# The last chunk's first residual split by PSUM bank and put behind the first h block, with statistics, gates and ups reordered around it

### What is the reference?

```python
attn = softmax(where(tril, einsum('bqd,bkd->bqk', layernorm(x), ctx) * d**-0.5, -inf))
x = x + tanh(g_xattn) * einsum('bqk,bkd->bqd', attn, ctx)
xn = layernorm(x)
h = silu(xn @ wg.T) * (xn @ wu.T)          # weights: integers / 127
x = x + tanh(g_ffn) * (h @ wd.T)
```

### Which lines change?

The residual of chunk 7 is no longer one step ahead of the first h product. It is done by PSUM bank: bank 0 (rows j = 0 of both pairs) after the first h product, bank 1 after the third. Down projection 0 waits for the read of bank 0 alone, through a new semaphore; down projection 3 waits for all of it. The statistics of chunk 2 move forward, one half ahead of the last row maximum and one ahead of the low part of chunk 0; the first half of chunk 3's statistics takes a place between the last reciprocals, and its second half goes behind the bank 1 residual. On TensorE, up 1 and the transposes of chunk 1 go ahead of gate 1, and ScalarE makes the high part of chunk 1 ahead of silu 1 instead of behind it.

```diff
--- before.py
+++ after.py
@@ -127,6 +127,7 @@
         probs_done, rsum_inverted, rrec_done = sem("probs_done"), sem("rsum_inverted"), sem("rrec_done")
         ones_ready = sem("ones_ready")
         pT_in_psum, pT_copied, pv_done, x1_done = sem("pT_in_psum"), sem("pT_copied"), sem("pv_done"), sem("x1_done")
+        last_first_bank_read = sem("last_first_bank_read")
         act_moments2_done = sem("act_moments2_done")
         bn2_done, moments2_done, rstd2_done, x1n_done = sem("bn2_done"), sem("moments2_done"), sem("rstd2_done"), sem("x1n_done")
         shift2_done, x1n_act_done = sem("shift2_done"), sem("x1n_act_done")
@@ -316,7 +317,9 @@
                 else:
                     pe.wait_ge(h_done, n + 1)
                 if k == 0:
-                    if c < 2:
+                    if c == 0:
+                        pe.wait_ge(last_first_bank_read, 1)
+                    elif c == 1:
                         pe.wait_ge(x1_done, CHUNKS)
                     else:
                         pe.wait_ge(y_done, c - 1)
@@ -375,9 +378,9 @@
             values(LAST)
             gate(0)
             up(0)
+            up(1)
+            x1_transposes(1)
             gate(1)
-            x1_transposes(1)
-            up(1)
             gate(2)
             up(2)
             for n in range(3, UNITS):
@@ -480,7 +483,6 @@
                 silu(n)
                 if n == 0:
                     moments2(2)
-                if n == 1:
                     high_part(1)
                 if n >= 1 and is_split(n - 1) and (n % HID != 1 or n // HID == LAST):
                     hidden_high_part(n - 1)
@@ -549,6 +551,15 @@
             def residual1(c):
                 for a in range(2):
                     residual1_of_pair(c, a)
+
+
+            def last_residual1_of_bank(j):
+                dve.wait_ge(rrec_done, CHUNKS)
+                for a in range(2):
+                    op = dve.scalar_tensor_tensor(out=x1[:, LAST, a, :, j], in0=ps_v[LAST % 2][:, j, a * (D + 1):a * (D + 1) + D],
+                                                  scalar=rrec[:, LAST, j, a:a + 1], in1=x_sb[:, LAST, a, :, j],
+                                                  op0=ALU.mult, op1=ALU.add)
+                op.then_inc(last_first_bank_read if j == 0 else x1_done, 1)
 
             def bn_stats2_of_pair(c, a):
                 if a == 0:
@@ -627,6 +638,7 @@
                 if s >= CHUNKS - 3:
                     moments2(s + 3 - CHUNKS)
                 if s == LAST - 1:
+                    bn_stats2_of_pair(2, 0)
                     row_maximum(LAST)
                 elif s >= 2:
                     residual1(s - 2)
@@ -635,24 +647,27 @@
             residual1_of_pair(LAST - 3, 1)
             gated_reciprocal(LAST - 2)
             residual1(LAST - 2)
+            bn_stats2_of_pair(2, 1)
             low_part(0)
             invert_rowsum(LAST - 1)
-            bn_stats2_of_pair(2, 0)
+            bn_stats2_of_pair(3, 0)
             gated_reciprocal(LAST - 1)
             residual1_of_pair(LAST - 1, 0)
             invert_rowsum(LAST)
             residual1_of_pair(LAST - 1, 1)
             gated_reciprocal(LAST)
-            bn_stats2_of_pair(2, 1)
-            residual1(LAST)
             for n in range(UNITS):
                 c, k = n // HID, n % HID
                 up_times(n)
                 if n == 0:
+                    last_residual1_of_bank(0)
                     low_part(1)
+                if n == 2:
+                    last_residual1_of_bank(1)
+                    bn_stats2_of_pair(3, 1)
                 if k == 2 and c >= 1:
                     residual2(c - 1)
-                if k == (0 if c >= 1 else 2) and c + 3 < CHUNKS:
+                if k == 0 and c >= 1 and c + 3 < CHUNKS:
                     bn_stats2(c + 3)
                 if k == 1 and 1 <= c < LAST:
                     low_part(c + 1)
```

### What did one profiled run look like?

One profiled execution on the slowest core, in us unless ns is written; L12 is line 12 of the kernel. 1 busy time (PEld: TensorE's weight loads), 2 busy tenths in 40 slices (PEclk: granted clock), 3 DMA queues, 4 the chain that ended last, 5 costly groups with the idle time before them and its releaser, 6 DMA issues.

```text
span 70.7 us, 1951 instructions
## 1 busy us (share of the span) xinstructions
PE 63.0 (89%) x682; PEld 44.4 (63%) x682; DVE 53.9 (76%) x145; ACT 52.5 (74%) x129; POOL 59.1 (84%) x95
## 2 busy tenths in 40 slices
PE   4999669999997969689989999999999999899940
PEld 4997457766774654426747768659567657547830
DVE  0299562899989899999798598798795693896650
ACT  5103789899987899586799399698798998969000
POOL 5579997989999699698999979979979999669800
DMA  0999999999997100000000400301203003003034
GB/s 3 298 310 358 328 375 361 339 346 358 334 295 197 24 0 9 0 0 0 0 0 0 158 0 0 148 0 49 100 0 144 14 0 148 0 0 148 0 154 143
DMA packets 8408, 9.09 MB, mean 129 GB/s; under 512 B 720, under 2 KB 5456, under 8 KB 8400
## 3 DMA queue, kind: packets, MB, share of 16 engines
q1 hardware_dynamic: 8400, 8.98, 38.8%
HBM read 6.88 MB, written 2.10 MB: 127 GB/s over the span
## 4 chain that ended last, share of the span: by engine, by line
PE 66%; DVE 10%; ACT 8%; POOL 7%; issue 4%; DVEq 0%; ACTq 0%
PE ps_v L333 14%; PE ps_s L243 7%; PE ps_x L213 6%; PE ps_t L228 6%; POOL hT_lo L745 5%; PE ps_s L285 5%; PE ps_s L284 5%; PE ps_v L266 4%; DVE x L543 3%; PE ps_t L280 3%; PE ps_v L284 3%; PE ps_v L285 3%; PE ps_s L252 3%; PE ps_x L284 3%; ACT xcT L400 3%
## 5 line engine op out<-in xcount | busy, mean ns | idle before, releaser
L745 POOL TENSOR_TENSOR hT_lo<-hT,hT_hi 128x512 f16<-128x512 f32 x15 | 17.4, 1160 | 3.0 <-ACT hT_hi L440 2.9
L582 DVE SCALAR_TENSOR_TENSOR hT<-ps_s,act_g 128x512 f32<-128x512 f32 x16 | 10.9, 689 | 5.3 <-ACT act_g L431 5.3
L431 ACT ACTIVATE act_g<-ps_v 128x512 f32<-128x512 f32 x16 | 9.5, 596 | 3.3 <-PE ps_v L285 3.3
L408 ACT ACTIVATE probs<-ps_s,negmax,rstd 128x64 f32<-128x64 f32 x32 | 10.4, 410 | 0.5 <-POOL negmax L705 0.3
L724 POOL TENSOR_SCALAR x1n<-x,negmean,rstd 128x128 f32<-128x128 f32 x22 | 9.7, 452 | 0.2
L440 ACT CAST hT_hi<-hT 128x512 f16<-128x512 f32 x15 | 9.2, 611 | 0.7 <-DVE hT L582 0.7
L333 PE MATMUL ps_v<-wd_half,hT_hi 128*128 128x128 f16 x68 | 9.3, 219 | 0.4 <-POOL hT_lo L745 0.3
L333 PE MATMUL ps_v<-wd_half,hT_lo 128*128 128x128 f16 x68 | 9.3, 219 | 0.0
L284 PE MATMUL ps_s<-x1T_hi,wu 128*128 128x512 f16 x24 | 9.1, 380 | 0.2 <-DVE hT_whole L582 0.2
L543 DVE SCALAR_TENSOR_TENSOR x<-ps_v,rrec,x_sb 128x128 f32<-128x128 f32 x32 | 9.1, 342 | 0.1
L285 PE MATMUL ps_s<-x1T_lo,wu 128*128 128x512 f16 x24 | 9.1, 379 | 0.0
(11 more groups left out here) (86 smaller groups left out, 145.5 us busy)
## 6 DMA issues: line engine op xcount, KB each, us to landing
x_sb<-in_x SPq DMA_DIRECT2D x8, 256.0 KB, 4.2
keys<-in_keysT SPq DMA_DIRECT2D x8, 256.0 KB, 5.3
values_sb<-in_vals SPq DMA_DIRECT2D x8, 256.0 KB, 7.5
out_y<-y SPq DMA_DIRECT2D x7, 256.0 KB, 2.0
out_y<-y SPq DMA_DIRECT2D x2, 128.0 KB, 1.7
wg_int<-in_w_gate SPq DMA_DIRECT2D x1, 192.0 KB, 7.4
wu_int<-in_w_up SPq DMA_DIRECT2D x1, 192.0 KB, 7.1
wd_int<-in_w_down SPq DMA_DIRECT2D x1, 192.0 KB, 6.3
```

Source lines behind the costliest of these rows:

```text
L408: op = act.activation(probs[:, c % 2, t, :], ps_s[c % 2][:, t * S:(t + 1) * S], ACT.Exp, scale=rstd1[:, i:i + 1], bias=negmax[:, c, t:t + 1])
L431: act.activation(act_g[:, n % 3], ps_g[n % 3], ACT.Silu, scale=GATE_SCALE).then_inc(silu_done, 1)
L582: dve.scalar_tensor_tensor(out=hidden(n), in0=ps_u[n % 2][:], scalar=UP_SHIFT, in1=act_g[:, n % 3], op0=ALU.mult, op1=ALU.mult).then_inc(h ...
L745: pool.tensor_tensor(hT_lo[:, m % 6], hidden(n), hT_hi[:, m % 6], ALU.subtract).then_inc(h_lo_done, 1)
```

### How fast was the old version?

| | us |
|---|---|
| median of 3 runs | 72.86 (72.83 to 72.99) |
| profiled execution, its own time | 72.49 |
| its span | 70.7 |
| PE busy | 63.0 (89%) |
| POOL busy | 59.1 (84%) |
| DVE busy | 53.9 (76%) |
| ACT busy | 52.5 (74%) |

### Did it help?

Change in run time: -1.5%.

The first set of runs gave 71.66 us (71.48 to 72.05, four runs) against 72.90 us before: 1.24 us less, ratio 0.9853, interval 0.9812 to 0.9895. A second set of ten on another occasion gave 72.29 us against 72.78 us, ratio 0.9891, interval 0.9843 to 0.9939. Four of those ten executions were in a slower state, which the median counts and the ratio leaves out: without them the median is 71.98 us, and the ratio means 0.79 us less than before (0.44 to 1.15). The runs of the changed kernel spread from 71.41 to 73.08 us; the median of all 14 is 72.05 us. So the change makes the kernel faster, by more than was forecast; how much more, the times alone fix badly.

The account below looks back on a forecast made before the run. TensorE's wait-free stretch from 36.8 us bounds the kernel. First h 1.0 us sooner, less 0.56 us residual, leaves about 0.4 us; with 0.2 us more before the moments, 0.2 to 0.4 remain: 72.86 less 0.33 gives 72.53 us, range 72.2 to 72.95.

Parts of the forecast that it names:

- The first h block, 1.0 us sooner: VectorE: 1.11 us of residual products leave the front of the first h product, less 0.1 us for statistics; about 1.0 us sooner.
- bank 0 residual ahead of the low part: VectorE: half of the last chunk's residual, about 0.56 us, then stands before the low part of chunk 1.
- What bounds the kernel: TensorE runs without a wait from 36.8 us almost to the tail; the change is worth how much sooner that stretch starts.
- the statistics operation at 29.10 us: VectorE: the second statistics operation moves from 29.10 us to ahead of the first low part, still ahead of the first h.
- the statistics in front of the last row maximum: VectorE: a 0.41 us operation replaces 0.32 us of idle time, so the row maximum and all behind come about 0.1 us later.
- 0.4 us for the low part of chunk 1: VectorE: about 0.4 us is left for that low part, gate 3 and the h blocks behind it.
- 0.2 us more ahead of the moments of chunk 3: VectorE: half the residual and one statistics operation (0.56 + 0.41 us) replace two statistics operations, 0.41 us each at most.
- The strongest way to a slower time: Statistics push the first gate back 0.4 us, bank 1's residual delays GpSimd's chain 0.2 us: 73.1 us; slower given 0.18.

### Why was the prediction wrong: the first h block was sized too small, and a wait behind it was put on the wrong engine?

The forecast was 72.53 us (72.2 to 72.95), faster by 0.33 us. The direction was right. The kernel took 71.66 us against 72.90 us, below the range; when it was run again it took 72.29 us against 72.78 us, and the ratio of those runs, 0.9891, means 0.79 us less. In the traces, counted from a point that the change does not reach (the seventh row maximum on VectorE, from which all distances below are taken), TensorE's long stretch starts 0.75 us sooner, more than twice the forecast.

**Main cause.** The low part of chunk 1 on VectorE starts 0.76 us sooner (8.50 us behind the row maximum in place of 9.26). This goes undiminished through the work behind it: h block 1 on VectorE, ScalarE's cast of h block 1, silu 3 and the cast of h block 2, one right behind the other, the moments of chunk 3 (0.75 us sooner), GpSimd's root and low part, and the down product of h block 2 (0.75 us). The low part had been held twice: by VectorE's own backlog, and by its input, the high part of chunk 1 from ScalarE, which ended at 30.91 us (30.34 + 0.57), just ahead of the low part's start at 31.07. Either hold alone is nearly as long as both. In the changed kernel with only the old order of TensorE and ScalarE put back, the first h kept its whole advance of 1.25 us and VectorE then waited 0.56 us for the high part: 0.07 us left of 0.75, 72.59 us. There the hold began on TensorE: gate 1 waited 0.64 us for the residual of chunk 6, and the transposes that the high part needs stood behind it. With only the last residual put back ahead of the first h block, the high part waited for VectorE: 0.10 us left, 72.57 us. The kernel before with the residual by bank and nothing else took 72.83 us against 72.89 us, no gain. The moved statistics are a third part: with them alone put back, 0.28 us are left by the trace, 72.54 us.

**How the forecast's sum missed.** Its three terms, against the trace: first h block 1.0 us sooner, measured 1.27; bank 0 residual ahead of the low part 0.56 us, measured 0.51; and of the 0.44 us left about 0.1 us taken off for the moments of chunk 3, measured nothing. The first makes 0.27 us of the difference between 0.33 and 0.75 us, the other two about 0.05 and 0.1 us.

**What bounds the kernel** (TensorE without a wait from 36.8 us almost to the tail, so the change is worth what it takes off the start of that stretch): right; from there to the end it is 33.9 us in both traces.

**The first h block, 1.0 us sooner: this step failed, in size.** The four residual products gave up 1.03 us of VectorE's row (29.44 to 30.47 us), close to the 1.11 us of the forecast. But the statistics operation at 29.10 us, which moves to a place ahead of the low part of chunk 0, was counted as still in front of the first h block at its full cost. It had taken 0.34 us (29.10 to 29.44 us), and at its new place it filled idle time: VectorE used to wait there for ScalarE's high part of chunk 0, which ended at 26.59 us, and started the low part at 26.61. With the statistics in front, that low part started only 0.11 us later (4.80 to 4.91 us behind the row maximum). And the statistics in front of the last row maximum, counted at 0.1 us, delayed it not at all (1.88 and 1.84 us). An operation's duration, 0.41 us, is longer than what it adds to a row of operations; the chain of waits has 0.33 us for it.

**0.4 us for the low part of chunk 1:** the bank 0 residual was sized well (0.51 us measured, 0.56 forecast); the result was 0.76 us because the first h was 0.27 us sooner than forecast. That the low part also needs ScalarE's high part, and that the reordering of TensorE and ScalarE is what makes room for the 0.76 us, was not in the argument at all. The change happened to remove that hold too; that the sum could leave it out was luck.

**0.2 us more ahead of the moments of chunk 3: this step failed, in the wait that it named.** VectorE had a residual and a statistics operation to do there instead of two statistics operations (0.97 against 0.82 us in the forecast, 0.15 and not 0.2), and they ended at 32.78 us; but the moments waited for ScalarE, which had its cast of h block 2 from 32.38 to 32.99 us and began the moments at 32.89. Before, too, the moments (33.90 us) followed that cast (33.39 to 34.00 us) and not the statistics, which ended at 33.60. With the bank 1 residual moved behind the fourth h block the moments came no sooner (11.36 us behind the row maximum, 11.34 in the changed kernel). The slack is small: with the statistics of chunks 2 and 3 at their old places, both halves of chunk 3's behind the residual, the moments do wait 0.15 us, and the stretch from the low part of chunk 1 to the moments is 0.24 us longer than in the changed kernel. So moving one half of chunk 3's statistics forward is most likely what kept the forecast loss from happening; that half was not moved alone.

**The strongest way to a slower time** (gate 0 pushed back by 0.4 us, GpSimd's chain by 0.2 us, 73.1 us): neither happened. Gate 0 began 5.70 us behind the row maximum before and 5.74 us after, and GpSimd's root came 0.75 us sooner.

**What stays open:** the difference between 0.75 us in the traces and 1.24 us in the first four runs. The two profiled executions differ by 1.01 us, and 0.26 us of that were there before the change acts. That point began anywhere from 21.55 to 22.42 us in eight profiles, and 21.55 us, the earliest, is that of the changed kernel's first profile. The ten repeated runs give 0.79 us by their ratio, so scatter is the likely reading of the rest, but only argued.

### What carries over to other kernels?

When an operation on the path waits for two engines that become ready at nearly the same time, moving either gives almost nothing (here at most 0.13 us at that operation) and moving both is what pays (0.76 us); look for the second hold before costing the first, and follow it back, because it may start on a third engine. Take the price of an operation that moves from the chain of waits and from the idle time at its new place, not from its duration. And before charging work to what follows it, look which of the inputs of the next step comes last: here 0.6 us of VectorE work ahead of the moments cost nothing, because ScalarE was later.

### What did the runs show of the hardware?

In one execution of the changed kernel, of 73.08 us, TensorE's granted clock fell to half (1.2 GHz) for about 3 us in the middle of the phase change. Each row is a stretch of the span in us, its length, and the busy time of PE, PEld (TensorE's weight loads), DVE, ACT and POOL with their instructions; then the granted clock, the DMA share and GB/s:

```profile
24.00:25.00 1.00, 0.67 (x18) 0.36 (x10) 1.00 (x5) 0.89 (x4) 0.68 (x3) 1.00 0.08 27
25.00:26.00 1.00, 0.51 (x4) 0.33 (x3) 0.96 (x5) 1.00 (x5) 1.00 (x3) 0.89 0.00 0
26.00:27.00 1.00, 1.00 (x6) 0.75 (x4) 1.00 (x5) 0.58 (x3) 1.00 (x2) 0.50 0.00 0
...
28.00:29.00 1.00, 1.00 (x21) 0.67 (x16) 0.75 (x5) 0.92 (x1) 1.00 (x4) 0.50 0.06 16
```

The granted clock, 1.00 in the first row, reads 0.50 at 26 and at 28 us. Ahead of it TensorE had waited three times, 0.46 us until 22.91, 0.33 us until 24.73 and 0.49 us until 25.67 us. The four transposes of x1 then took 1.06 us where they took 0.66 us in the first profile of the changed kernel, and the down product of h block 2 began 15.33 us behind the row maximum in place of 14.26: about 1.1 us that nothing in the source accounts for. The other seven profiles had the full clock there, with a wait of up to 0.70 us ahead of the same transposes, so the waits alone do not tell when it happens. The Trainium skill, page "TensorE: Matmul & The Clock Gate", section "What's actually happening", gives the lower level (1.2 GHz) to an idle engine; in this execution TensorE was working between waits of at most half a microsecond when it fell (busy for 0.67 and 0.51 us of the two microseconds before), so the run does not bear that row of the page out as stated.
